# The third weight bank's first piece lands in the x buffers, and the fourth x tile is loaded behind it

## The diff under test

Piece 10 gets a buffer of its own: the first 1584 columns of `xo`, which hold all of its first half and part of its second. It is asked for when three x tiles have been split. The load of the fourth x tile follows behind the split of piece 10, and so does that of the fifth. Piece 11 goes to the staging half that piece 8 leaves, instead of the half of piece 9. The row halves of tiles 0 and 1 and the gate constants are asked for around and behind pieces 10 and 11. On ScalarE the high part of the fourth x tile moves behind piece 11, the second bias and the second column sums. The orders of VectorE, GpSimd and TensorE stay.

```diff
-        stage_in = [sem(f"stage_in{n}") for n in range(12)]
+        stage_in = [sem(f"stage_in{n}") for n in range(13)]
...
         buffers = [staging[:, k * BANK0:(k + 1) * BANK0] for k in range(J)] + \
-                  [staging[:, k * 4 * BANK0:(k + 1) * 4 * BANK0] for k in range(2)] + [stage[:, 0, :], stage[:, 1, :]]
-        where = [n if n < 8 else 8 + n % 2 if n < N0 else 10 + (n - N0) % 2 for n in range(NCH)]
+                  [staging[:, k * 4 * BANK0:(k + 1) * 4 * BANK0] for k in range(2)] + \
+                  [xo[:, :, :].rearrange("p u d -> p (u d)")[:, 0:4 * BANK0], stage[:, 0, :], stage[:, 1, :]]
+        where = [n if n < 11 else 8 if n == 11 else 11 + (n - N0) % 2 for n in range(NCH)]
         turn = [where[:n].count(where[n]) + 1 for n in range(NCH)]
-        before = [[] if n < 8 else [0, 1, 2, 3] if n == 8 else [4, 5, 6, 7] if n == 9 else [10, 11] if n == N0 else [n - 2]
+        before = [[] if n < 8 or n == 10 else [0, 1, 2, 3] if n == 8 else [4, 5, 6, 7] if n == 9 else
+                  [8] if n == 11 else [9, 11] if n == N0 else [n - 2]
                   for n in range(NCH)]
...
             chunk(8)
             chunk(9)
-            sp.wait_ge(x_lo, 2)
-            load_xt(3, 1)
+            sp.wait_ge(x_lo, 3)
+            chunk(10)
+            load_xr0(0, 0)
+            chunk(11)
+            load_xr0(1, 1)
             sp.dma_start(gbc[:, :], a["gvec"].to_broadcast([P, gbc.shape[1]])).then_inc(gates_in, 16)
-            load_xr0(0, 0)
-            load_xr0(1, 1)
-            chunk(10)
-            chunk(11)
             load_xr12(0, 0)
             sp.wait_ge(cond_dve, 6)
             sp.dma_start(cond_rows, ctxo).then_inc(cond_out, 16)
-            sp.wait_ge(x_lo, 3)
+            sp.wait_ge(*low_of(10))
+            load_xt(3, 1)
             load_xt(4, 0)
...
             split_hi(10)
             y_high(2, 0)
-            x_high(3, 3, 1)
             split_hi(11)
             bias0_of(1)
             column_sums(1)
+            x_high(3, 3, 1)
             bias0_of(2)
```

## The program it belongs to

```python
# layer 0: conv-like mix of the 64 channels per batch, then a routed FFN; x1 = x + ffn(mixed)
att = softmax(mlp(embedding))                                # per batch
agg_w = einsum('bk,koi->boi', att, weight[..., 0]); agg_b = att @ bias_k
mixed = einsum('boi,bih->boh', agg_w, x) + agg_b[:, :, None]
h = relu(layernorm(mixed @ gw1.T + gb1)); gates = h @ gw2.T + gb2     # top 2 of 8, softmax, capacity
out = mixed @ weight.T + lora(mixed, gates)                           # rank 16, 8 experts
# layer 1: grouped convolution along the row with 9 taps + context, then
# result = y @ W.T + b + attention-weighted lora(y);  x = x1 + result
```

## Where the time went without the edit

| | before |
|---|---|
| median of 3 runs | 1270.36 us (1270.06 to 1270.95) |
| the profiled execution's own time | 1270.63 us |
| its span | 1268.8 us |
| TensorE busy | 1259.7 us (99%) |
| VectorE busy | 848.7 us (67%) |
| ScalarE busy | 307.4 us (24%) |
| GpSimd busy | 230.5 us (18%) |
| granted TensorE clock | 1.000 |

### Its profile

How to read it: one execution, slowest core, us unless ns; L and a number is a source line. 1 busy time by engine, 2 the same in 40 slices (tenths; PEclk the granted TensorE clock), 3 DMA queues, 4 the chain that set the end, 5 groups by cost and what they waited for, 6 DMA issues and landing times.

```text
span 1268.8 us, 21210 instructions
## 1 busy us (share of the span) xinstructions
PE 1259.7 (99%) x6967; PEld 1168.7 (92%) x6967; DVE 848.7 (67%) x2170; ACT 307.4 (24%) x652; POOL 230.5 (18%) x169
## 2 busy tenths in 40 slices
PE   9999999999999999999999999999999999999998
PEld 8999999999999998889889888888888988988887
DVE  6887867766667667765765675675676576567563
ACT  6323332322232334121121121121112112112110
POOL 1244532222322321001001001000100100100100
PEclk9999999999999999999999999999999999999999
DMA  8355433333333258423323322422422332332210
GB/s 291 104 151 162 155 110 111 116 135 121 115 108 117 100 186 256 123 74 120 88 70 106 105 70 89 121 70 88 117 76 78 118 85 70 108 103 70 95 46 34
DMA packets 84600, 141.57 MB, mean 112 GB/s; under 512 B 6736, under 2 KB 53200, under 8 KB 84560
## 3 DMA queue, kind: packets, MB, share of 16 engines
q1 hardware_dynamic: 84560, 141.06, 35.9%
HBM read 88.59 MB, written 52.45 MB: 111 GB/s over the span
## 4 chain that ended last, share of the span: by engine, by line
PE 95%; DMA 2%; DVE 2%; ACT 1%; issue 0%; SPq 0%; DVEq 0%; ACTq 0%
PE ps L1317 29%; PE ps L1319 29%; PE ps L1318 29%; PE ps L1486 5%; PE ps L1488 2%; DMA xo<-in_xt 1%; DVE weights L935 1%; DMA z<-x_round 1%; DMA x_round<-biased 0%; DMA staging<-in_w 0%; PE ps L1581 0%; DVE part L1150 0%; PE ps L1452 0%; PE ps L1475 0%; SPq L413 0%
## 5 line engine op out<-in xcount | busy, mean ns | idle before, releaser
L1317 PE MATMUL ps<-weights,lhs_h 128*128 128x512 f32 (+3 forms) x1408 | 498.3, 354 | 1.4 <-ACT lhs_h L857 1.0
L1318 PE MATMUL ps<-weights,lhs_h 128*128 128x512 f32 (+3 forms) x1408 | 489.6, 348 | 0.0
L1319 PE MATMUL ps<-weights,lhs_l 128*128 128x512 f32 (+3 forms) x1408 | 489.0, 347 | 0.0
L1317 PEld LDWEIGHTS ps<-weights,lhs_h 128*128 128x128 f32 x1408 | 264.7, 188 | 25.5 <-issue 1.6
L1319 PEld LDWEIGHTS ps<-weights,lhs_l 128*128 128x128 f32 x1408 | 264.4, 188 | 20.8
L1318 PEld LDWEIGHTS ps<-weights,lhs_h 128*128 128x128 f32 x1408 | 264.7, 188 | 19.5
L692 POOL TENSOR_TENSOR xo<-row,wsum 128x512 f32<-128x512 f32 x60 | 76.9, 1308 | 649.3 <-DMA out_x<-xo 649.3
L1317 PE MATMUL ps<-weights 128*128 128x396 f32 (+1 forms) x376 | 128.9, 343 | 0.0
L1319 PE MATMUL ps<-weights 128*128 128x396 f32 (+1 forms) x376 | 128.6, 342 | 0.0
L1318 PE MATMUL ps<-weights 128*128 128x396 f32 (+1 forms) x376 | 128.5, 342 | 0.0
L728 ACT ACTIVATE part<-ps 128x396 fp32r<-128x396 f32 (+1 forms) x96 | 48.1, 501 | 244.3 <-PE ps L1319 244.3
(11 more groups left out here) (195 smaller groups left out, 1623.6 us busy)
## 6 DMA issues: line engine op xcount, KB each, us to landing
row<-spill SPq DMA_DIRECT2D x30, 576.0 KB, 4.4
z<-x_round SPq DMA_DIRECT2D x64, 256.0 KB, 5.1
out_x<-xo SPq DMA_DIRECT2D x31, 512.0 KB, 2.7
xo<-in_xt SPq DMA_DIRECT2D x30, 512.0 KB, 3.3
x_round<-row SPq DMA_DIRECT2D x60, 256.0 KB, 2.0
row<-in_xr SPq DMA_DIRECT2D x31, 394.0 KB, 3.2
spill<-row SPq DMA_DIRECT2D x31, 394.0 KB, 3.2
staging<-in_w SPq DMA_DIRECT2D x8, 832.0 KB, 7.1
```

The costliest lines, as they stand in the source:

```text
L1317: pe.matmul(out_ap, lhs[0], rhs[0], start=first, stop=False, skip_group_check=True)
L1318: pe.matmul(out_ap, lhs[0], rhs[1], start=False, stop=False, skip_group_check=True)
L1319: return pe.matmul(out_ap, lhs[1], rhs[0], start=False, stop=last, skip_group_check=True)
```

## On the chip

Change in run time: -0.16%.

The changed kernel takes 1268.67 us (median of 17 runs, 1267.62 to 1269.25), the kernel before in the same comparison 1270.36 us (17 runs, 1269.23 to 1272.5): 1.69 us less. The ratio is 0.9984, with a 95% interval of 0.9978 to 0.9991, so the kernel became faster, by 0.16%. The profiled execution after took 1269.23 us, of which 1267.5 us are its span.

What follows compares the result with a forecast made beforehand. TensorE, busy 99% of the span, was the bound, with 2.5 us of waits as ceiling. The first wait gone and 0.3 to 1.3 us of the second staying saved 1.2 to 2.3 us: 1268.6 us, range 1267.5 to 1270.1.

Steps and rivals of the forecast that it cites:

- the only two waits of TensorE: Before the second and third tile's mixes, both for VectorE's eviction: 0.92 and about 1.57 us by starts, ceiling 2.5 us.
- the first wait: TensorE before the second tile's mix: 0.75 us waiting, 0.92 us by the starts, predicted to go entirely.
- The mechanism: Third bank's first piece, asked for five microseconds earlier in the x buffers, moves the whole VectorE chain forward by 1.1 us.
- the one term that was mis-sized: VectorE's pair of small subtractions, 1.37 us beside GpSimd's addition, about 0.9 us too long; half expected back.
- The guess of a half: GpSimd's addition, some three microseconds earlier beside a long split, may free VectorE's small subtractions: half of about 0.9 us regained.
- the second wait: TensorE before the third tile's mix: 1.43 us waiting, about 1.57 by starts; 0.3 to 1.3 us predicted to stay.
- The fourth x tile: Its load, asked for at about 28 us, is needed by TensorE only after 41: large slack.
- The rival in the prediction: Fourth x tile's load lands late, holding ScalarE's queue and first gate: about 1271.3 us; slower by over 0.2% had chance 0.07.
- After it TensorE runs without a gap: Behind the third tile's mix TensorE has no gap, so the saving of 1.2 to 2.3 us should reach the end.

## Review

### Why the prediction was right

The forecast was 1268.6 us, by 1.2 to 2.3 us saved in the only two waits of TensorE where the change acts, those of the second and the third tile's mix; the median came out at 1268.67 us, 1.69 us less. (The forecast's own terms, the first wait of 0.92 us gone and 0.3 to 1.3 of the second's 1.57 left, add up to 1.2 to 2.2 us, not 2.3.) By the starts in the traces the two waits together fell from 2.49 us to 0.49. The mechanism was the one forecast. That the number came within 0.07 us is partly luck: at the two waits more was won than the middle of the forecast, and not all of it is in the medians.

**The cause.** Behind both waits stood VectorE, whose chain of splits and mix matrices began 1.1 us late because the third bank's first piece was asked for only when a staging buffer came free (21.68 us). In the x buffers it is asked for at 16.20, and VectorE splits it at 26.37 instead of 27.35, with no wait. With that request held back again, and with it those behind it in its queue, the rest of the change kept, the split waited 1.30 us, TensorE waited 0.84 and 1.42 us again, and the kernel took 1270.56 us, as before the change (1270.32 us beside it). That is the main cause, shown by a run. From the first tile's mix to the third's the change won 2.08 us (10.86 to 8.78): about 1.25 us by the arrival itself and about 0.83 us by a collision of VectorE with GpSimd that no longer happens. The second number was measured by bringing the collision back, the first is the rest.

**The collision: the one term that was mis-sized.** The prediction saw that a pair of VectorE's small subtractions had taken about 0.9 us too long beside an addition on GpSimd, and counted on half of that coming back. All of it came back: the pair takes 0.47 us instead of 1.37. With the addition pushed back onto the pair by three copies on ScalarE that nothing reads, the pair took 1.32 us and the third mix came 0.83 us later. The guess of a half was made because the addition would meet a long split instead; in fact it met the end of the product after the split, took 1.21 us itself instead of 1.05, and then ran beside the reduction, which was not held up (0.69 us). That this hangs on the place of the addition, and might have come out otherwise, was shown in the kernel before: with the addition moved some 2.6 us forward alone, it started beside the split, ended later and held up that product, which took 1.54 us instead of 0.68; the kernel took 1270.35 us, no gain.

**What stayed.** Of the second wait, that of the third tile's mix, 0.3 to 1.3 us were forecast to stay: 0.49 us stayed by the starts (0.37 us in the record). VectorE's chain is still what the third mix waits for.

**The fourth x tile.** It was asked for at about 28 us as forecast and ScalarE had it at 31.95; TensorE took it at 41.73. It held ScalarE's queue for 3.16 us without harm. The rival in the prediction, that this load would hold the queue and make the kernel slower, is a real one: it is the move of that step behind piece 11, the bias and the column sums that avoids it. With the step left ahead of them the kernel took 1272.19 us, 1.87 us over the kernel before; the forecast had given 1271.3 for such a case. About 1.5 us were then lost in matmuls at a lower granted clock behind two longer waits (last section), a price that the forecast did not count.

**"After it TensorE runs without a gap": not quite.** At the passage to the second layer TensorE stands still three times. Its timeline there in the kernel before:

```profile
493.48 0.39 PE L1317 MATMUL ps<-weights,lhs_h 128*128 128x320 f32 x1 [0.96 <-ACT lhs_h L857]
...
501.09 0.30 PE L1452 MATMUL ps<-consts,tmpw 128*128 128x128 f32 x1 [0.54 <-DVE tmpw L1130]
...
509.99 0.41 PE L1317 MATMUL ps<-weights,lhs_h 128*128 128x320 f32 x1 [0.43 <-DVE weights L935]
```

and in the changed kernel:

```profile
486.08 0.36 PE L1477 MATMUL ps<-conv_hl,weights 128*128 128x256 f32 x1 [0.50 <-DVE biased L1119]
...
492.60 0.38 PE L1319 MATMUL ps<-weights,lhs_h 128*128 128x320 f32 x1 [1.23 <-ACT lhs_h L859]
...
508.61 0.41 PE L1319 MATMUL ps<-weights,lhs_h 128*128 128x320 f32 x1 [0.45 <-DVE weights L937]
```

The idle times sum to 1.93 us before and 2.18 us after. By the starts of the same matmuls, the changed kernel keeps its lead of 1.89 us unaltered from the third mix to 487 us (on the clock of the kernel before), and behind the passage it is 1.38 us (509.99 against 508.61): 0.51 us of the lead were lost there, and from there to the end it stays the same within 0.05 us.

The same sum was 1.77 us in the execution profiled with the request held back, 1.69 with the collision brought back, 3.23 with the addition moved alone, and 1.23 with ScalarE's old order. The last one reached the passage 2.68 us behind the kernel before and left it 1.80 us behind. Two readings are open: the passage differs from execution to execution, or it takes back part of any lead and of any delay. One profile of each kernel cannot part them. The medians, which do not hang on one execution, keep 1.69 us of the 2.08 won between the mixes; the one pair of spans (1268.8 and 1267.5) shows 1.3. The chain of waits runs through several DMA transfers there; which of them varies was not tried.

### What to carry to other kernels

When the matrix engine is busy for 99% of the span, list its few waits, follow each back to the chain behind it, and count what the first late link of that chain costs: here a load that waited for a buffer until 21.68 us, while another buffer had been free since about 16.5 us. When steps move, look at what VectorE and GpSimd will then be doing at the same moment: an addition of 1 us on GpSimd cost VectorE between 0.4 and 0.9 us here, or nothing, depending on which operation it met and how far into it. And when a load is moved later, move the step that waits for it behind the steps that need not wait; with the old order the same loads took 1272.19 us, slower than no change.

### What the runs showed of the hardware

How VectorE and GpSimd hold each other up. When GpSimd's addition had started first, VectorE's operations took longer: a pair of small subtractions 1.37 and 1.32 us instead of 0.47, a pair of casts 1.20 instead of 0.42, a product of two tensors 1.54 and 1.05 instead of 0.68. Each ended within 0.2 us of the addition's end plus its own usual time. Two operations were not held up by an addition beside them: a reduction (0.69 us with it and without) and a subtraction that reads one operand from PSUM, where the matrix products land (0.56 us with it and without). When VectorE's operation had started first, the addition was the longer one: 1.21 us instead of 1.05 beside the end of a product, 1.63 and 2.14 us beside the long split. So, these two apart, the operation that starts second waits, by these times, for the first to end. The Trainium skill states this (SBUF — State Buffer, section "Who interferes with whom"): a VectorE instruction with two inputs in SBUF contends with a GpSimd instruction that reads SBUF, copies and casts can contend, a reduction on this chip does not, and issue order decides who blocks. The traces here agree, by the numbers above. In the list of costly lines such a hold is not seen as waiting: it stands as a longer busy time of the held operation.

TensorE's clock. With ScalarE's order put back, TensorE stood still for 1.42 us before the column sums' second half and for 2.12 us before the third mix, and the granted clock was 0.60 in the stretch from 39 to 41 us and 0.70 from 41 to 44 us, part of it at the lower level of 1.2 GHz: matmuls of 392 columns came every 0.33 us instead of 0.18 until 42.6 us. The ten between 39.30 and 42.62 took 1.5 us more than at 0.18 us each. Waits of 0.75 and 1.43 us, as in the kernel before, left the clock at 1.00.
